# A graph-attention layer with residual and layer norm: rows turned two slots ahead, finished rows kept in DRAM, weights centred first

## What was changed

- `turn`, `high` and `low` work on tile s + 1 up to slot 52 and on tile s + 2 after it, in two PSUM banks instead of one; the queries give up their second bank, `sd` has three places instead of two for source rows, and the gathered rows have six places instead of four.
- The ring of finished tiles shrinks from 36 to 6. The first 32 finished tiles are stored to DRAM (`put_rows`), fetched again at two in five slots from slot 48 on (`fetch_rows`) and scattered then; the others are scattered in the slot after their norm.
- At the start, the weights are centred as soon as they are there, the identity is added after it, and the bias is centred after TensorE is let go. The low parts of three of the four weight blocks are worked out on GpSimd.
- `low_mv` moves ahead of `low_e` and `take_z` on VectorE, `high_mv` and `keep_ends` ahead of `square_z` on ScalarE. The entries' steps begin one slot earlier.
- The sums of the tail take each message in two rounded parts (float32r), 32 matmuls instead of 16 in float32.
- The destination flags are loaded into two alternating places.

```diff
-RIN = 4
+RIN = 6
-RD = 10
+RS, RD = 3, 11
-RZ = 36
+RZ, RB = 6, 2
+LEAD_FROM = 52
+BACK_PACE = 2
+STASH = SCATTER_FROM - LAG - 8
...
-        TAIL = TILES + LAG - 3
+        TAIL = TILES + LAG - 4
+        def turn_bank(t):
+            return bank[6 if t > LEAD_FROM and t % 2 else 0]
+        def turned_in(s):
+            return [s + 1] if s < LEAD_FROM else [s + 1, s + 2] if s == LEAD_FROM else [s + 2]
-        def scattered_by(s):
-            return max(0, min(s - LAG - 7, (s - SCATTER_FROM + 1) * 5 // 4, TILES))
+        def back_by(s):
+            return max(0, min((s - SCATTER_FROM + 1) * BACK_PACE // 5, STASH))
...
+            def put_rows(t):
+                if 0 <= t < STASH:
+                    sp.wait_ge(rows_ready, t + 1)
+                    sp.dma_start(finished.ap()[t], zout[:, t % RZ, :]).then_inc(put[t % RZ], 16)
+            def fetch_rows(n):
+                sp.wait_ge(put[n % RZ], uses(n) * 16)
+                over(sp, put_out[n % RB], n // RB * 16)
+                sp.dma_start(back[:, n % RB, :], finished.ap()[n]).then_inc(fetched[n % RB], 16)
...
+            def split_weights(n):
+                parts, at_col, w = raw_weights[n]
+                hi, lo = (a[:, :, at_col:at_col + D] for a in parts)
+                pool.wait_ge(cast, n + 1)
+                nc.gpsimd.tensor_tensor(lo, w, hi.bitcast(F32), ALU.subtract).then_inc(split, 1)
...
+            def scatter_back(n):
+                pool.wait_ge(fetched[n % RB], (n // RB + 1) * 16)
+                scatter_rows(n, back[:, n % RB, :], put_out[n % RB])
...
-                for t in range(scattered_by(s - 1), scattered_by(s)):
-                    scatter(t)
+                scatter(s - LAG - 8)
+                for n in range(back_by(s - 1), back_by(s)):
+                    scatter_back(n)
...
-            dve.wait_ge(loaded_y, 16 * 2)
+            dve.wait_ge(loaded_y, 16)
+            then(nc.vector.tensor_reduce(mean[:, 0:KC], w_y[:], AX.X, ALU.add))
+            then(nc.vector.tensor_scalar(mean[:, 0:KC], mean[:, 0:KC], 1.0, 1.0 / D, ALU.add, ALU.mult))
+            for c in range(KC):
+                then(nc.vector.tensor_scalar(w_y[:, c], w_y[:, c], mean[:, c:c + 1], None, ALU.subtract))
             dve.wait_ge(pool_const, 4)
             for c in range(KC):
                 diag = w_y[:, c, c * P:(c + 1) * P]
                 then(nc.vector.tensor_tensor(diag, diag, ident[:], ALU.add))
+            nc.vector.engine_nop().then_inc(consts, 1)
+            dve.wait_ge(loaded_b, 16)
...
-                low(s + 1)
+                for t in turned_in(s):
+                    low(t)
                 compare(s)
+                low_mv(s - 7)
                 if s % 2:
                     low_e((s + 1) // 2)
                 take_z(s - LAG)
-                low_mv(s - 7)
...
+            def t_low_part(b):
+                dve.wait_ge(t_high, b + 1)
+                nc.vector.tensor_tensor(emv_part[1][:, b, :], zrec[:, b, :], emv_part[0][:, b, :].bitcast(F32),
+                                        ALU.subtract).then_inc(t_low, 1)
...
-                over(pe, low_ready, t)
+                over(pe, low_ready, t - 1 if t > LEAD_FROM + 1 else t)
...
-                pe.wait_ge(t_mv, i + 1)
+                pe.wait_ge(t_low, i + 1)
                 for b in range(EB):
-                    ins = nc.tensor.matmul(entry_bank(b), esame[i][:, b * EW:(b + 1) * EW],
-                                           emv[:, i, :], start=(i == 0), stop=(i == EB - 1))
+                    for part in range(2):
+                        ins = nc.tensor.matmul(entry_bank(b), esame[i][:, b * EW:(b + 1) * EW], emv_part[part][:, i, :],
+                                               start=(i + part == 0), stop=(i == EB - 1 and part == 1))
```

More of the change, by code:

```diff
@@ L48 @@
 PER_SLOT = 4
-SIGNALS = 12
 SCATTER_FROM = 48
-LATE = 11
 SLOTS_FIRST = 7
-FLAGS_FROM = 8
-MARKS_FROM = 40
+FLAGS_FROM = 2 * PER_SLOT
+MARKS_FROM = 10 * PER_SLOT
 BOTH = 60
+LEAD_FROM = 52
+BACK_PACE = 2
+STASH = SCATTER_FROM - LAG - 8
 AHEAD, AHEAD_FROM, AHEAD_STEP = 42, 50, 3
-assert RZ % SIGNALS == 0 and EDGE_GROUPS % FLAG_STEPS == 0 and ENTRIES % EB == 0 and EW <= P
+assert EDGE_GROUPS % FLAG_STEPS == 0 and ENTRIES % EB == 0 and EW <= P
 ALU = mybir.AluOpType
@@ L129, in build @@
         staged = rows_in[:, RIN:]
-        sd = [sb(f"sd{i}", [P, 2 + RD, D], F32R) for i in range(2)]
+        sd = [sb(f"sd{i}", [P, RS + RD, D], F32R) for i in range(2)]
         kv = sb("kv", [P, RK, 2 * H, HC])
@@ L165, in build @@
         flat = area[:].rearrange("p n d -> p (n d)")
-        late = flat[:, (RV + RMV + 2 * EG + LATE) * D:]
-        target_row = late[0:EG * H, 0:EDGE_GROUPS * P].bitcast(I32)
-        target = target_row.rearrange("p (g e) -> p g e", e=P)
+        late = flat[:, (RV + RMV) * D:]
+        STEP = EDGE_GROUPS // FLAG_STEPS
+        target = late[0:EG * H, 0:2 * STEP * P].bitcast(I32).rearrange("p (n g e) -> p n g e", n=2, e=P)
         bias_kvq = flat[:, 0:3 * D]
-        early = flat[:, (RV + RMV + 2 * EG) * D:]
-        marks = early[:, 0:7 * TILES].rearrange("p (n t) -> p n t", t=TILES)
-        assert 7 * TILES <= LATE * D
+        assert 2 * STEP * P <= 2 * EG * D and 7 * TILES <= (RZ + RB) * D
+        marks = late[:, 2 * EG * D:2 * EG * D + 7 * TILES].rearrange("p (n t) -> p n t", t=TILES)
         col_i, end_i, inner = marks[:, 0:2].bitcast(I32), marks[:, 2:4].bitcast(I32), marks[:, 4:7]
@@ L181, in build @@
         y_flat = y[:].rearrange("p r j d -> p (r j d)")
-        esame = [x_flat[0:EW, i * ENTRIES:(i + 1) * ENTRIES] for i in range(EB)]
+        esame = [sb(f"esame{i}", [EW, ENTRIES], F32R) for i in range(EB)]
         epk, etot, egoes = (x_flat[0:H, (EB + i) * ENTRIES:(EB + i + 1) * ENTRIES] for i in range(3))
-        zrec, emv, ez = (y_flat[0:EW, i * EB * D:(i + 1) * EB * D].rearrange("p (b d) -> p b d", b=EB) for i in range(3))
+        zrec, ez = (y_flat[0:EW, i * EB * D:(i + 1) * EB * D].rearrange("p (b d) -> p b d", b=EB) for i in range(2))
+        emv_part = [sb(f"emv_part{i}", [EW, EB, D], F32R) for i in range(2)]
         erun, epeak, eupto, ekeep = (y_flat[0:H, 3 * EB * D + i * ENTRIES:3 * EB * D + (i + 1) * ENTRIES]
@@ L197, in build @@
         loaded_y = sem("loaded_y")
+        loaded_b = sem("loaded_b")
+        split = sem("split")
         loaded_w = sem("loaded_w")
@@ L200, in build @@
         loaded_f = [sem(f"loaded_f{n}") for n in range(FLAG_STEPS)]
+        flags_done = sem("flags_done")
         loaded_m = sem("loaded_m")
@@ L259, in build @@
         rows_ready = sem("rows_ready")
-        scattered = [sem(f"scattered{r}") for r in range(SIGNALS)]
+        scattered = [sem(f"scattered{r}") for r in range(RZ)]
+        put = [sem(f"put{r}") for r in range(RZ)]
+        fetched = [sem(f"fetched{r}") for r in range(RB)]
+        put_out = [sem(f"put_out{r}") for r in range(RB)]
         ends_kept = sem("ends_kept")
@@ L271, in build @@
         t_mv = sem("t_mv")
+        t_high = sem("t_high")
+        t_low = sem("t_low")
         t_summed = sem("t_summed")
@@ L276, in build @@
         t_out = sem("t_out")
-        turn_b, kv_b, small_b = bank[0], bank[1:3], bank[5]
+        kv_b, small_b = bank[1:3], bank[5]
         aT_ps = small_b[0:EG * H, 0:P]
-        ends_ps = [bank[i][0:H, 0:ENTRIES] for i in (3, 7)]
+        ends_ps = [bank[i][0:H, 0:ENTRIES] for i in (3, 6)]
         weight_ps = small_b[:, P:P + EG * H]
@@ L326, in arrivals, with stashed_at, uses @@
             return sum((ahead_of(u) is None) == (ahead_of(t) is None) for u in range(t % RIN, t + 1, RIN))
-        def scattered_by(s):
-            return max(0, min(s - LAG - 7, (s - SCATTER_FROM + 1) * 5 // 4, TILES))
+        def stashed_at(r):
+            return len(range(r, STASH, RZ))
+        def uses(t):
+            return len(range(t % RZ, t + 1, RZ)) - (0 if t < STASH else stashed_at(t % RZ))
+        def back_by(s):
+            return max(0, min((s - SCATTER_FROM + 1) * BACK_PACE // 5, STASH))
         raw_weights = ((w_s, 0, w_y[:]), (w_kv, 0, w_raw[:, :, 0]), (w_kv, D, w_raw[:, :, 1]),
@@ L342, in extra @@
             if p >= FRONT:
-                n, m = 1 + (p - FRONT - FLAGS_FROM) // 4, (p - FRONT - MARKS_FROM) // 2
-                if p % 4 == 0 and 1 <= n < FLAG_STEPS:
+                n, m = 1 + (p - FRONT - FLAGS_FROM) // PER_SLOT, (p - FRONT - MARKS_FROM) // 2
+                if (p - FRONT) % PER_SLOT == 0 and 1 <= n < FLAG_STEPS:
                     return [("flags", n)]
-                return [("marks", m)] if p % 2 == 0 and 0 <= m < 3 else []
+                return [("marks", m)] if (p - FRONT - MARKS_FROM) % 2 == 0 and 0 <= m < 3 else []
             k = (p - EXTRAS_FROM) * 2
@@ L350, in build @@
         assert EXTRAS_FROM + len(extras) / 2 <= FRONT
-        assert (MARKS_FROM + 6) / PER_SLOT < LAG + 7
-        assert FLAGS_FROM == 2 * PER_SLOT and FLAG_STEPS < LAG + 7 + LATE
+        assert (MARKS_FROM + 6) / PER_SLOT < LAG + 7 and FLAG_STEPS < LAG
```

(88 more changed lines are left out.)

31 lines of the change are left out of this document (15 added, 16 removed).

## The program it belongs to

```python
q = (x @ Wq + bq).reshape(n, H, C)
k = (x @ Wk + bk).reshape(n, H, C)
v = (x @ Wv + bv).reshape(n, H, C)
e = (edge_attr @ We).reshape(-1, H, C)
kj = k[src] + e
alpha = jnp.einsum('ehc,ehc->eh', q[dst], kj) / jnp.sqrt(jnp.float32(C))
amax = jax.ops.segment_max(alpha, dst, num_segments=n)
ea = jnp.exp(alpha - amax[dst])
denom = jax.ops.segment_sum(ea, dst, num_segments=n)
alpha = ea / (denom[dst] + 1e-16)
msg = (v[src] + e) * alpha[:, :, None]
out = jax.ops.segment_sum(msg, dst, num_segments=n)
out = out.reshape(n, H * C) + (x @ Ws + bs)
x = _layernorm(x + out, axis=-1)
```

## Where the time went without the edit

| | |
|---|---|
| median of 3 runs | 1256.98 us (1254.47 to 1258.38) |
| profiled execution | 1255.9 us, span 1254.1 us |
| TensorE matmuls busy | 1207.4 us (96%) |
| VectorE busy | 1071.7 us (85%) |
| GpSimd busy | 858.8 us (68%) |
| ScalarE busy | 747.7 us (60%) |
| granted TensorE clock, mean | 0.989 |

### One profiled run, no edit

One profiled execution on the slowest core, in us unless ns is written; L12 is line 12 of the kernel. 1 busy time (PEld: TensorE's weight loads), 2 busy tenths in 40 slices (PEclk: granted clock), 3 DMA queues, 4 the chain that ended last, 5 costly groups with the idle time before them and its releaser, 6 DMA issues. The chain is left out here.

```text
span 1254.1 us, 26960 instructions
## 1 busy us (share of the span) xinstructions
PE 1207.4 (96%) x7651; PEld 1096.4 (87%) x7651; DVE 1071.7 (85%) x3333; ACT 747.7 (60%) x2263; POOL 858.8 (68%) x748
## 2 busy tenths in 40 slices
PE   7799999999999999999999999999999999999983
PEld 6588888888888988889999999999999899999872
DVE  4789888787878878799999999999999999999983
ACT  2544455556555555566666666666666666666661
POOL 1566766566556656656877878778787678877864
PEclk9899999999999999999999999999999999999996
DMA  6799888778888887853434434444344444444311
GB/s 201 272 302 318 314 276 286 275 260 281 278 275 279 272 277 268 279 171 103 120 117 139 122 125 139 128 146 142 124 142 142 135 123 151 145 128 139 112 61 41
DMA packets 106715, 238.57 MB, mean 190 GB/s; under 512 B 24597, under 2 KB 39113, under 8 KB 106568
## 3 DMA queue, kind: packets, MB, share of 16 engines
q1 hardware_dynamic: 78152, 167.50, 40.0%
q0 software_dynamic: 28416, 69.35, 17.9%
HBM read 156.05 MB, written 88.78 MB: 195 GB/s over the span
## 5 line engine op out<-in xcount | busy, mean ns | idle before, releaser
L533 POOL DMA_INDIRECT rows_in<-xrows_dram,slot x308 | 372.1, 1208 | 85.2 <-issue 81.8
L1138 PE MATMUL bank<-w_y,xT 128*128 128x256 f32 x1568 | 373.0, 384 | 16.1 <-DVEq L753 8.3
L1138 PEld LDWEIGHTS bank<-w_y,xT 128*128 128x128 f32 x1568 | 288.4, 192 | 51.3 <-issue 8.8
L1158 PE MATMUL bank<-w_kv,sd 128*128 128x512 f32 x1176 | 309.8, 399 | 0.0
L561 POOL DMA_INDIRECT out_dram<-area,where x196 | 218.3, 1114 | 61.8 <-issue 56.2
L627 ACT ACTIVATE square<-y 128x256 f32<-128x256 f32 x392 | 159.7, 409 | 167.7 <-DVE var L834 103.8
L1158 PEld LDWEIGHTS bank<-w_kv,sd 128*128 128x128 f32 x1176 | 210.6, 188 | 35.4
L637 ACT CAST sd<-bank 128x512 fp32r<-128x512 f32 x196 | 115.2, 588 | 158.3 <-PE bank L1150 158.2
L524 POOL TENSOR_TENSOR rstd<-var,half 128x4 f32<-128x4 f32 x98 | 115.9, 1183 | 109.9 <-DVE var L834 108.2
L1158 PE MATMUL bank<-w_s,sd 128*128 128x256 f32 x1176 | 190.0, 297 | 0.4 <-DVE area L983 0.4
L826 DVE TENSOR_TENSOR y<-bank,bias_s 128x512 f32<-128x512 f32 x196 | 134.3, 685 | 63.4 <-PE bank L1138 63.0
(11 more groups left out here) (123 smaller groups left out, 1750.9 us busy)
## 6 DMA issues: line engine op xcount, KB each, us to landing
xT<-xt_dram SPq DMA_DIRECT2D x98, 512.0 KB, 4.5
out_dram<-y SPq DMA_DIRECT2D x98, 512.0 KB, 4.0
eT<-et_dram SPq DMA_DIRECT2D x98, 256.0 KB, 2.7
dst_all<-dst_row_dram SPq DMA_DIRECT2D x49, 256.0 KB
ahead<-rows_in SPq DMA_DIRECT2D x42, 256.0 KB, 4.5
rows_in<-ahead SPq DMA_DIRECT2D x84, 128.0 KB, 3.0
rows_in<-xrows_dram,slot POOLq DMA_INDIRECT x392
out_dram<-area,where POOLq DMA_INDIRECT x196
```

The lines of the kernel that those rows point to most:

```text
L533: nc.gpsimd.indirect_dma_start(out=rows_in[:, t % RIN, i, :], out_offset=None, in_=xrows, in_offset=bass.IndirectOffsetOnAxis(ap=slot[:, t ...
L1138: ins = nc.tensor.matmul(node_bank(p)[:, i * D:(i + 1) * D], xT[:, u % RX, c, 2 * b + i, :], w_y[:, c, :], start=(c == 0), stop=(c == KC - 1))
L1158: ins = nc.tensor.matmul(to, rows[a][:, c * P:(c + 1) * P], weights[b][:, c, :], start=(first and n == 0), stop=(last and n == len(terms) ...
```

## Forecast, written ahead of the run

The prediction took TensorE to bound nearly the whole span, with few waits to remove. Its terms summed to -7.1 us, near 1250 us from 1256.98, with a range of 1244 to 1256 us.

## On the chip

Run time went up by 0.75%.

The changed kernel takes 1266.3 us (median of 8 runs, 1265.3 to 1267.9) against 1257.2 us (8 runs): 1.0075 times the time of before, 95% interval 1.0064 to 1.0086. It is slower by 9 us where I had forecast 7 us less.

The account below looks back on a forecast made before the run.

Parts of the forecast that it names:

- TensorE bounds the span, its waits are few: Whole span: TensorE busy 1207.4 of 1254.1 us, so moving work on other engines gains only where TensorE really waits.
- Start: Before the first matmul: centring waits for one load and skips the bias, which leaves a chain from 5.05 to 8.3 us; -1.3 us.
- Front: Preparation of the weights: three splits moved from VectorE to idle GpSimd, ahead of a 7.7 us TensorE wait; -1.8 us.
- Turning rows two slots ahead: Turns on `low`: working two slots ahead removes at most the 1.4 us of L1150 waits; -1 us.
- Drain: Slots after the last queries: `low_mv` placed earlier and entry steps a slot earlier, of 3.8 us waits on L965; -1.5 us.
- Tail: Final sums: 9.07 us of full-precision matmuls become 32 rounded ones, 4.2 us together, perhaps twice that at low clock; -2.5 us.
- The detour of finished rows through DRAM: Node stage stores and later reloads: 8.4 MB more written and read, TensorE not waiting for DMA there; charged +1 us.
- my strongest rival: Node stage: 32 stores delay loads or gathers, TensorE waits 0.4 us per such slot, ending near 1263; slower had chance 0.08.
- The chance of 0.08 for slower: Whole kernel: probability given to a result slower by over 0.3%, beside 0.77 for faster and 0.15 for within 0.3%.

## Review

### Why the prediction was wrong

**What the loss is.** The main cause lies in a line that I passed over. The ring for gathered rows went from four tiles to six (`RIN`), and the code that fills it before the first slot went with it. GpSimd therefore issued ten gathers in a row instead of six, and the norms of the nodes, next in its queue, came 4.7 us later (57.5 against 52.7 us). TensorE stopped for 4.2 us and ran the next sixteen matmuls in 5.4 us instead of 3.6, at a granted clock of 0.66 in that stretch. With the gathers spread over later slots and nothing else altered, the kernel took 1260.7 us instead of 1266.3: 5.6 of the 9 us. With the old orders and the old slot for the picking of ends put back beside that, it took 1258.3 us, 1.0004 of the kernel before (0.9992 to 1.0016), so the drain holds the second part of the loss, 2.4 us. My sum took only the changes that carried a purpose; a depth constant changed the order of work on an engine that others wait for, and I put it at nothing without a look.

**"TensorE bounds the span, its waits are few."** Right, and it is why the gains could not be large. But then a new wait costs in full, the 4.2 us here and 1.8 us of low clock behind it, and I listed only waits that could go.

**Start, -1.3 us, by centring the weights without a wait for the bias.** Mis-sized. VectorE was done at 5.8 us instead of 8.2, and then TensorE waited for the first node data until 7.9 us, where it had started at 8.3: -0.4. I took the old releaser away and didn't ask what would end the wait next.

**Front, -1.8 us, by splits on GpSimd.** The step failed. Its own two splits took 2.74 us where VectorE's took 1.29, and VectorE slowed beside it: scaling 2.16 us instead of 1.14, the query's split 2.32 instead of 0.75. With all splits back on VectorE the kernel took 1265.8 us, the same. The Trainium skill says in "SBUF — State Buffer", section "SBUF: two separate sides", that VectorE and GpSimd share one pair of ports, which the instruction that starts first holds to its end; on VectorE's side that goes for operations in a two-port mode and, against a GpSimd operation that reads SBUF, for those with two inputs in SBUF. These rows agree with it: both engines read two inputs in SBUF in the splits, and the query's two took 2.32 us instead of 0.75. The Trainium skill's "GPSIMD Engine Reference", section "Elementwise — side-by-side cycle accounting", gives a `tensor_tensor` of 2048 float32 values a partition on GpSimd 1.96 times VectorE's time. Here it is 1.37 us to 0.65 a piece, 2.1 times, though beside a working VectorE.

**Turning rows two slots ahead, -1 us.** Not refuted, and not shown either. The waits of the turns on their low parts went from 1.4 to 0.7 us. With rows turned one slot ahead the kernel took 1268.1 us, 1.7 more, but the intervals overlap, and those waits were 1.1 us, 0.4 more. Between the last node pair and the last queries the kernel lost 2.0 us in all, of which about 1.5 are 5 us at a mean clock of 0.66 after a stop of 1.7 us for the queries' only bank. The stop itself cost nothing against before, when TensorE stood still for 2.3 us at the same place. In the kernel with the gathers spread out the same stop had no low clock behind it, and the stretch took 664.8 us against 664.3 before.

**Drain, -1.5 us, by low parts of messages (`low_mv`) placed earlier and by picking the segments' ends and starting the entries' steps one slot earlier.** Failed, with the wrong sign: from the last queries to the last messages' matmuls it took 22.2 us instead of 16.8. I took "earlier in the program" for "earlier in time". About half of this is the earlier slot: three entry steps, 2.05 us together, came ahead of the last messages in VectorE's queue, where one of 0.95 had stood, and the picking waited 1.7 us for ScalarE. With only this put back, the stretch took 19.5 us; the kernel as a whole was not faster by it (1267.0 us, four runs). The new order shows as well. VectorE has little other work between messages and their low parts in the drain, so `low_mv` placed first stands still for ScalarE's cast; placed after `take_z`, it fills that time. Two rows of the changed kernel's timeline show such a slot:

```profile
1218.21 0.43 DVE L1037 TENSOR_TENSOR mv_part<-area,mv_part 128x256 fp32r<-128x256 f32 x1 [0.47 <-ACT mv_part L729]
1218.56 0.42 DVE L1055 SCALAR_TENSOR_TENSOR area<-bank,bias_z 128x256 f32<-128x256 f32 x1
```

It is 0.47 us a time, and 2.8 us over six times in the end stage, on an engine that others wait for only in part. With the old orders and the picking a slot later, beside the spread gathers, the kernel took 1258.3 us, 2.4 less, and this stretch 19.3 us, hardly less than the 19.5 with the picking alone; how the 2.4 us divide between the two is not shown. The rest, 2.5 us against the kernel before, is by the rows of the traces the clock. It is at 1.2 GHz from 9 us after the last queries in the changed kernel and from 21 us before. With the old orders it still fell after 8 us, and the same work then took 11.0 us where it had taken 8.6, the picking 2.8 instead of 1.5. A kernel with unused matmuls in the drain and the new orders held a higher clock (0.97 in its last stretch against 0.65) and took 1260.4 us against 1260.7, but there VectorE set the end; it took 5.9 us from the end of the picking's slot to the last low part in both. What makes the clock fall earlier was not found.

**Tail, -2.5 us, by sums in rounded parts.** The mechanism was right, the size wrong. The matmuls take 5.69 us instead of 9.07, at the low clock for the most part, and from their start to the statistics' end the tail is shorter by 3.7 us. What I left out stands ahead of it: from the last messages' matmuls to the sums it takes 8.9 us instead of 7.3. ScalarE has to round the first entry, and in its queue that comes after the last rows' norms; these wait for a place in the ring of finished tiles, which went from 36 places to six, that is, for a scatter to land. The chain of waits of the changed kernel:

```profile
1239.68 2.41 DMA out_dram<-area,where
1242.18 0.60 ACT area L755
1242.78 0.30 ACT emv_part L794
1243.11 0.44 DVE emv_part L1188
```

Before, these norms had 36 places and ScalarE had nothing to do for the entries. At the very end it is 1.7 us longer from the last scatter's issue to the end of the span (7.4 against 5.7 us), in the changed kernel and in every variant of it; that was not explained. From the last messages' matmuls to the end of the span all this leaves 0.3 us of gain.

**The detour of finished rows through DRAM, +1 us.** Not more than that as far as the traces show, though no run leaves it out, and my strongest rival (TensorE waits 0.4 us in each slot with such a store, 1263 us in all) didn't come true: with gathers spread out, the stores still in place, the last node pair started at 540.0 us against 541.1 before.

**The range.** 1244 to 1256 us held nothing on the other side, though I had named a slower outcome of 1263. That this figure lies near 1266 is luck, as its cause was another. The chance of 0.08 for slower took the detour for the only danger.

### What to carry to other kernels

A constant that deepens a ring also lengthens the burst that fills it; look at what stands behind that burst in the same in-order queue, and let the lead grow over later steps. Where two streams share engines, an operation moved forward gains only if its input is ready there; otherwise its wait replaces useful work, and it delays whatever it now stands ahead of, here the last messages. When a wait is to be removed, find the arrival that would end it next, and count that one.

### What the runs showed of the hardware

- A stop of TensorE of 4.2 us was followed by about 5 us at a mean clock of 0.66: the stop cost 1.8 us more than itself, in sixteen matmuls.
- A stop of 1.7 us for the queries' bank, at 1000 to 1010 us in six traces, was followed by 5 us at a mean clock of 0.66 or 0.67 in three of them and by a clock of 1.00 in the other three. The low spell lengthened the stretch from the last node pair to the last queries by about 1.5 us (666.3 against 664.8).
- VectorE operations of 128x256 float32 took 1.9 and 3.1 times as long beside two-input GpSimd operations: four scalings 2.16 us against 1.14, two splits 2.32 against 0.75.
- An indirect gather of 128 rows of 1 KB took 1.26 us of GpSimd's queue; four more of them in a row delayed its next operation by 4.7 us.
- The store and reload of 32 tiles (8.4 MB, mean traffic 195 instead of 190 GB/s) cost nothing that the node stage shows, at a DMA share of 0.84 to 0.86: with the gathers spread out its last pair starts at 540.0 us against 541.1 before.
